# A coupled RWKV layer on eight cores: value products in plain fp32, normalisation moved between engines, contiguous loads

## The diff under test

The v products become plain fp32 products of the loaded weights and the mixed tile; the split parts, their buffers and semaphores go, and the halving of the output weights becomes a factor 2 in the logarithm of the denominator. Tiles 2 to 7 are normalised on GpSimd alone, all four blocks; tile 1 on VectorE alone. The own tile's reciprocal deviation is made on ScalarE as exp(-0.5 ln(var + eps)), its shift on VectorE. The host lays out weights and x so that each partition's data are contiguous, and small weights are joined. On ScalarE the Gelu table, the first columns, the scaling of d_own, store_shares(7) and exponentials(3) and (5) change places. The state tiles, `turned` and `den` get buffers of their own, and the warm-up loop has four turns instead of five.

```diff
-LN_VECTOR = {0: (1, 2, 3, 4), 1: (0, 1, 2)}
-LN_SCALAR = {0: (0,), 1: (3,)}
+LN_VECTOR = {0: (1, 2, 3, 4), 1: (0, 1, 2, 3)}
+LN_SCALAR = {0: (0,), 1: ()}
...
-    x_tiles = x.rearrange("(g s p) c -> g p s c", s=SUB, p=P)
+    x_tiles = x.rearrange("(g p) (s c) -> g p s c", p=P, c=C)
...
-        den = flat(x_all[:, 4, :, :])
+        den = sb("den", M, TN)
...
-        state = [flat(x_all[:, 1 + c, :, :]) for c in range(2)]
-        turned = flat(x_all[:, 3, :, :])
+        turned = sb("turned", M, TN)
+        state = [sb(f"state_{c}", M, TN) for c in range(2)]
...
-        WARM_UP = 5
+        WARM_UP = 4
...
         def ln_scalar(n):
-            return LN_SCALAR.get(n, (3,))
+            return LN_SCALAR.get(n, ())
...
@@ gpsimd
             def reciprocal_deviation(n, a, b):
-
+                pool.wait_ge(s_mv, blocks_until(n))
                 G.tensor_scalar(var_eps[:, n, a:b], meanvar[:, n, a:b, 1], LN_EPS, None, ALU.add).then_inc(s_ve, 1)
-                pool.wait_ge(s_ve, deviations(n) + (a == EDGES))
+                pool.wait_ge(s_power, 2)
+                pool.wait_ge(s_ve, n + 1)
                 G.tensor_tensor(rstd[:, n, a:b], var_eps[:, n, a:b], power[:, a:b], ALU.pow).then_inc(s_rstd, 1)
...
-            def low_part(n):
-                pool.wait_ge(s_vhigh, n)
-                if n > V_LOWS:
-                    pool.wait_ge(s_vp, M * (n - V_LOWS))
-                G.tensor_tensor(low_v(n), mixed_v(n), high_v(n).bitcast(F32), ALU.subtract).then_inc(s_vlow, 1)
...
-            layer_norm(0)
-            layer_norm(1)
+            reciprocal_deviation(0, EDGES, EDGES + 1)
+            reciprocal_deviation(1, 0, SUB)
...
@@ scalar
+            def own_deviation():
+                act.wait_ge(s_power, 2)
+                act.wait_ge(s_mv, SUB)
+                S.activation(log_var[:, :], meanvar[:, 0, 0:SUB, 1], ACT.Ln, bias=eps[:, :]).then_inc(s_logvar, 1)
+                act.wait_ge(s_logvar, 1)
+                S.activation(rstd[:, 0, 0:SUB], log_var[:, :], ACT.Exp, scale=-0.5).then_inc(s_rstd0, 1)
...
-            def high_part(n):
-                act.wait_ge(s_vmix, M * n)
-                if n > V_HIGHS:
-                    act.wait_ge(s_vp, M * (n - V_HIGHS))
-                S.copy(high_v(n), mixed_v(n)).then_inc(s_vhigh, 1)
...
-            S.preload_act_table(ACT.Gelu)
+            own_deviation()
             normalise(0)
...
+            S.preload_act_table(ACT.Gelu)
+            gelu1(0, (0,))
+            gelu1(0, (1,))
...
             S.preload_act_table_set(EXP_LN_SET)
-            act.wait_ge(s_wv, 16)
-            S.copy(w_v_high[:, :, :], w_kvr[:, 1, :, :]).then_inc(s_wvhigh, 1)
             store_shares(3)
-            normalise(4)
-            high_part(1)
             store_shares(4)
-            normalise(5)
-            high_part(2)
             exponentials(1)
             store_shares(5)
-            normalise(6)
-            high_part(3)
             exponentials(2)
             store_shares(6)
-            normalise(7)
-            high_part(4)
-            store_shares(7)
-            high_part(5)
             act.wait_ge(s_mix0, 2 * M)
             for m in range(M):
                 S.activation(d_own[:, m, :], d_own[:, m, :], ACT.Copy, scale=scalar(R_MIX, m)).then_inc(s_rscale, 1)
-            high_part(6)
             exponentials(3)
+            store_shares(7)
             exponentials(4)
-            act.wait_ge(s_wro, 32)
-            S.activation(w_o[:, :, :], w_o[:, :, :], ACT.Copy, scale=0.5).then_inc(s_wo, 1)
-
+            exponentials(5)
             S.preload_act_table(ACT.Gelu)
             global_act(0)
             global_act(1)
             act.wait_ge(s_const, 2)
             global_act(2)
-            high_part(7)
             S.preload_act_table_set(EXP_LN_SET)
-            exponentials(5)
             exponentials(6)
...
-            S.activation(rec[:, :, :], den[:, :, :], ACT.Ln).then_inc(s_ln, 1)
+            S.activation(rec[:, :, :], den[:, :, :], ACT.Ln, scale=2.0).then_inc(s_ln, 1)
...
@@ vector
+            def own_shift():
+                (k,) = ln_scalar(0)
+                dve.wait_ge(s_rstd0, 1)
+                V.scalar_tensor_tensor(out=shift[:, 0, k:k + 1], in0=meanvar[:, 0, k, 0:1], scalar=-1.0,
+                                       in1=rstd[:, 0, k:k + 1], op0=ALU.mult, op1=ALU.mult).then_inc(s_shift0, 1)
...
@@ tensor, project_v
-                    pe.wait_ge(s_vhigh, n)
-                    pe.wait_ge(s_vlow, n)
-                    pe.wait_ge(s_wvlow, 1)
+                    pe.wait_ge(s_wv, 16)
+                    pe.wait_ge(s_vmix, M * n)
...
-                    mm(bank, w_v_low[:, k, columns], high_v(n)[:, k, :], start=(k == 0), stop=False)
-                    mm(bank, w_v_high[:, k, columns], low_v(n)[:, k, :], start=False, stop=False)
-                    last = mm(bank, w_v_high[:, k, columns], high_v(n)[:, k, :], start=False, stop=(k == M - 1))
+                    last = mm(bank, w_kvr[:, 1, k, columns], mixed_v(n)[:, k, :], start=(k == 0), stop=(k == M - 1))
```

More of the change, by code:

```diff
@@ L42, with rwkv_coupled_ffn @@
 NVEC = DIST + PREFIX
-def rwkv_coupled_ffn(nc, x, edges_in, x_own_t, vec, distance_in, wk_t, wv_t, wr_t, wo_t, cn_w1, cn_w2, cn_w3,
-                     cn_w4, gc_w1, gc_w2, gc_w3, out):
-    T, C = x.shape
+def rwkv_coupled_ffn(nc, x, edges_in, x_own_t, vec, distance_in, wk_p, wv_p, wr_p, wo_p, cn_w1_p, cn_rest_p,
+                     gc_p, out):
+    NE, C = edges_in.shape
     M = C // P
-    TN = T // CORES
+    NT = CORES
+    TN = x_own_t.shape[1]
+    T = NT * TN
     SUB = TN // P
     HALF = TN // 2
[L52 to L56, removed]
-    x_tiles = x.rearrange("(g s p) c -> g p s c", s=SUB, p=P)
+    D2 = P
+    D3 = (cn_rest_p.shape[1] - M * D2) - P
+    assert M == 2 and D3 == 64 and SUB * C == 2 * TN and NE == 2 * NT
+    x_tiles = x.rearrange("(g p) (s c) -> g p s c", p=P, c=C)
     out_chunks = out.rearrange("(m p) t -> m p t", p=P)
@@ L72, in rwkv_coupled_ffn @@
         w_c1 = sb("w_c1", M, C)
[L73 to L78, removed]
+        w_crest = sb("w_crest", M * D2 + D3 + P)
+        w_c2 = w_crest[:, 0:M * D2].rearrange("p (k n) -> p k n", n=D2)
+        w_c3 = w_crest[:, M * D2:M * D2 + D3]
+        w_c4 = w_crest[:, M * D2 + D3:M * D2 + D3 + P]
+        w_g = sb("w_g", M * D2 + D3 + P)
+        w_g1 = w_g[:, 0:M * D2].rearrange("p (k n) -> p k n", n=D2)
+        w_g2 = w_g[:, M * D2:M * D2 + D3]
+        w_g3 = w_g[:, M * D2 + D3:M * D2 + D3 + P]
         ident = sb("ident", P)
@@ L101, in rwkv_coupled_ffn @@
         var_eps = sb("var_eps", NT, SUB + 1)
+        eps = sb("eps", 1)
+        log_var = sb("log_var", SUB)
         neg_mean = sb("neg_mean", NT, SUB + 1)
@@ L115, in rwkv_coupled_ffn @@
         mixed = sb("mixed", MIXED, M, TN)
[L116 to L121, removed]
         sums = sb("sums", M, NT + 1)
@@ L201, in rwkv_coupled_ffn @@
         s_negdecay = sem("decay_ready")
-        s_wo = sem("out_weights_halved")
         s_stat = sem("stats_done")
@@ L207, in rwkv_coupled_ffn @@
         s_nm = sem("negative_mean_done")
+        s_logvar = sem("own_variance_log_done")
+        s_rstd0 = sem("own_rstd_done")
+        s_shift0 = sem("own_shift_done")
         s_rstd = sem("rstd_done")
@@ L225, in rwkv_coupled_ffn @@
         s_vmix = sem("v_mix_vector_done")
[L226 to L229, removed]
         s_rscale = sem("r_mix_scaled")
@@ L291, in blocks_until @@
             return sum(blocks(i) for i in range(n + 1))
-        def deviations(n):
-            return n + 1 + (n > 0)
         def ln_vector(n):
@@ L332, in mixed_v @@
             return flat(x_all[:, n, :, :])
[L334 to L338, removed]
         def ring(n, w):
@@ L352, in _, with by_chunk @@
         def _(sp):
-            def by_row(w):
-                return w.rearrange("(k p) n -> p k n", p=P)
+            def by_chunk(w):
+                return w.rearrange("p (k n) -> p k n", k=M)
             def load_x(n):
@@ L362, in _ @@
             load_x(1)
-            sp.dma_start(w_c1[:, :, :], by_row(cn_w1)).then_inc(s_wc1, 16)
-            sp.dma_start(w_kvr[:, 0, :, :], by_row(wk_t)).then_inc(s_wk, 16)
+            sp.dma_start(w_c1[:, :, :], by_chunk(cn_w1_p)).then_inc(s_wc1, 16)
+            sp.dma_start(w_kvr[:, 0, :, :], by_chunk(wk_p)).then_inc(s_wk, 16)
+            sp.dma_start(w_crest[:, :], cn_rest_p).then_inc(s_wc, 16)
             load_x(2)
-            sp.dma_start(w_c2[:, :, :], by_row(cn_w2)).then_inc(s_wc, 16)
-            sp.dma_start(w_c3[:, :], cn_w3).then_inc(s_wc, 16)
-            sp.dma_start(w_c4[:, :], cn_w4).then_inc(s_wc, 16)
+            sp.dma_start(w_kvr[:, 1, :, :], by_chunk(wv_p)).then_inc(s_wv, 16)
             load_x(3)
-            sp.dma_start(w_kvr[:, 1, :, :], by_row(wv_t)).then_inc(s_wv, 16)
             sp.dma_start(distance, distance_in).then_inc(s_dist, 16)
@@ L373, in _ @@
                 load_x(n)
[L374 to L378, removed]
```

(86 more changed lines are left out.)

## What the kernel has to compute

```python
xn = layernorm(x)                       # (x - mean) / sqrt(var + 1e-5)
xx = shift_by_one_token(xn)
k = (xn * mix_k + xx * (1 - mix_k)) @ Wk.T      # likewise v with mix_v, Wv and r with mix_r, Wr

def step(carry, kv):                    # over all 4096 tokens, for each channel
    p, q, o = carry
    no = max(o, u + kt);  A = exp(o - no);  Bc = exp(u + kt - no)
    y = (A * p + Bc * vt) / (A * q + Bc)
    no2 = max(w + o, kt); A2 = exp(w + o - no2); B2 = exp(kt - no2)
    return (A2 * p + B2 * vt, A2 * q + B2, no2), y
s = (sigmoid(r) * wkv) @ Wo.T

gf = global_net(mean of xn over tokens)          # three small layers
out = xn
for _ in range(3):                      # coupling_net: 256 -> 256 -> 128 -> 64 -> 1, gelu, sigmoid
    combined = 0.7 * gf + 0.3 * coupling_net(out)
    out = out + (0.1 + adaptive_range * (combined - 0.5) * 2) * twist(out)
return x + s * silu(out)
```

## The kernel as it stood

| | before |
|---|---|
| time, median of 3 (range) | 124.86 us (119.57 to 125.2) |
| profiled execution: its own time, span of its slowest core | 117.38 us, 115.5 us |
| spans of the 8 cores | 113.8 to 115.5 us |
| mean granted TensorE clock, by core | 0.954 to 0.983 |
| busy PE / DVE / ACT / POOL | 100.0 / 98.4 / 81.5 / 49.6 us |
| DMA packets | 7542, 7.35 MB, 6896 of them under 2 KB |
| chain that ended last, by engine | PE 33%, ACT 31%, DVE 21%, issue 7%, DMA 3%, POOL 1% |

### Its profile

How to read it: one execution, slowest core, us unless ns; L and a number is a source line. 1 busy time by engine, 2 the same in 40 slices (tenths; PEclk the granted TensorE clock), 3 DMA queues, 4 the chain that set the end, 5 groups by cost and what they waited for, 6 DMA issues and landing times.

```text
span 115.5 us, 1367 instructions; the slowest of 8 cores (113.8 to 115.5 us)
## 1 busy us (share of the span) xinstructions
PE 100.0 (87%) x360; PEld 56.7 (49%) x360; DVE 98.4 (85%) x234; ACT 81.5 (71%) x138; POOL 49.6 (43%) x77
## 2 busy tenths in 40 slices
PE   3999999999999979799997999891399999998900
PEld 3996365444555343445464887460145554644300
DVE  0468999999469999995999999999998559999981
ACT  4517694768597999959996899999602299824730
POOL 3362849960488989999791981000000000000000
PEclk9999999999999999999999999999756999999995
DMA  0989996960000000000000000000000002200004
GB/s 20 248 206 353 255 314 205 347 213 0 0 0 9 3 0 0 0 0 0 0 0 0 9 0 0 0 0 0 0 0 0 0 0 81 101 0 0 0 6 176
DMA packets 7542, 7.35 MB, mean 64 GB/s; under 512 B 800, under 2 KB 6896, under 8 KB 7536
## 3 DMA queue, kind: packets, MB, share of 16 engines
q1 hardware_dynamic: 7360, 7.24, 20.8%
q10 hardware_dynamic: 176, 0.04, 0.2%
HBM read 6.75 MB, written 0.52 MB: 63 GB/s over the span
## 4 chain that ended last, share of the span: by engine, by line
PE 33%; ACT 31%; DVE 21%; issue 7%; DMA 3%; POOL 1%; DVEq 0%; ACTq 0%; POOLq 0%
ACT weight L526 6%; PE ps L1039 6%; PE ps L1065 6%; PE ps L1134 5%; PE ps L1020 4%; DVE mixed L727 4%; DVE stats L689 3%; DVE x_all L730 3%; DMA x_all<-x 3%; PE ps L1123 3%; ACT v_high L533 3%; DVE weight L754 2%; ACT mixed L543 2%; ACT xn_stage L543 2%; ACT xn_stage L546 2%
## 5 line engine op out<-in xcount | busy, mean ns | idle before, releaser
L1065 PE MATMUL ps<-mixed,w_kvr 128*128 128x512 f32 x56 | 25.0, 592 | 0.0
L431 POOL TENSOR_TENSOR v_low<-x_all,v_high 128x1024 fp32r<-128x1024 f32 x7 | 17.4, 2498 | 3.1 <-PE ps L1093 3.1
L1065 PEld LDWEIGHTS ps<-mixed,w_kvr 128*128 128x128 f32 x56 | 10.2, 190 | 11.0 <-issue 10.3
L1091 PE MATMUL ps<-v_high,w_v_low 128*128 128x512 f32 x28 | 15.1, 541 | 0.0
L689 DVE BATCH_NORM_STATS2 stats<-x_all 128x6 f32<-128x256 f32 x32 | 11.2, 409 | 4.6 <-DMA x_all<-x 4.6
L727 DVE SCALAR_TENSOR_TENSOR mixed<-ps,vecs,weight 128x512 f32<-128x512 f32 x14 | 10.3, 738 | 2.5 <-ACT weight L491 2.5
L489 ACT ACTIVATE prev_v<-ps,one_minus 128x512 f32<-128x512 f32 x14 | 9.7, 693 | 2.9 <-PE ps L1020 2.8
L1092 PE MATMUL ps<-v_low,w_v_high 128*128 128x512 f32 x28 | 11.4, 408 | 0.0
L1093 PE MATMUL ps<-v_high,w_v_high 128*128 128x512 f32 x28 | 11.4, 408 | 0.0
L1134 PE MATMUL ps<-h,w_c 128*128 128x512 f32 x12 | 7.5, 762 | 4.3 <-ACT h L499 4.3
L1020 PE MATMUL ps<-ident,xn_stage 128*128 128x128 f32 x64 | 9.2, 278 | 2.0 <-DVE x_all L730 1.4
(11 more groups left out here) (143 smaller groups left out, 196.1 us busy)
## 6 DMA issues: line engine op xcount, KB each, us to landing
x_all<-x SPq DMA_DIRECT2D x7, 512.0 KB, 10.1
x_all<-x SPq DMA_DIRECT2D x2, 256.0 KB, 4.0
x_all<-x_own_t SPq DMA_DIRECT2D x1, 512.0 KB, 3.8
out<-h SPq DMA_DIRECT2D x2, 256.0 KB, 2.1
w_c<-cn_w SPq DMA_DIRECT2D x1, 256.0 KB, 7.5
w_kvr<-wk_t SPq DMA_DIRECT2D x1, 256.0 KB, 7.7
w_kvr<-wv_t SPq DMA_DIRECT2D x1, 256.0 KB, 9.4
r_tanh<-distance_in SPq DMA_DIRECT2D x1, 256.0 KB, 7.6
```

What stands on the lines that cost most here:

```text
L431: G.tensor_tensor(low_v(n), mixed_v(n), high_v(n).bitcast(F32), ALU.subtract).then_inc(s_vlow, 1)
L1065: last = mm(ps[:, k_pair(n) + m, :], w_kvr[:, 0, k, columns], mixed[:, ring(n, 0), k, :], start=(k == 0), stop=(k == M - 1))
L1091: mm(bank, w_v_low[:, k, columns], high_v(n)[:, k, :], start=(k == 0), stop=False)
```

## Expected

Bound by TensorE to about 31 us, then VectorE, mostly ScalarE from about 52 to 82 us, then activations and TensorE. 0.8 + 4 + 2.5 - 1 = 6.3 us off 115.5 us, 5.5%: 113 us likeliest, range 109 to 118.5.

## Timing with the edit

The edit saved 3.8% of the run time.

| | before | after |
|---|---|---|
| time, median of 10 executions (range) | 122.21 us (117.5 to 127.13) | 113.82 us (113.38 to 129.01) |
| ratio to before, 95% interval | 1 | 0.9623 [0.9557, 0.969] |
| profiled execution: own time, span of its slowest core | 117.38 us, 115.5 us | 113.75 us, 112.0 us |
| spans of the 8 cores | 113.8 to 115.5 us | 109.8 to 112.0 us |

The kernel became faster by 3.8%.

What follows compares the result with a forecast made beforehand.

Steps and rivals of the forecast that it cites:

- A plain product costs 0.86 us, a split one 0.69, +4.8 us of work: On TensorE, value products: four plain passes at 0.86 us against three split passes at 0.69 us, +4.8 us over 28 steps.
- these 4.8 us fall mostly into idle time: On TensorE: the added 4.8 us of work falls mostly into the 4.34 us idle ahead of the second coupling layer.
- The clock should hold once the idle time is filled, 2.5 us: Second coupling layer on TensorE: without idle time ahead, its granted clock, near half before, should hold, saving 2.5 us.
- 1 us for value products late in the kernel: Late in the kernel, value products standing between net layers on TensorE were to cost 1 us.
- The scan weights start 4 us sooner: On the chain over ScalarE: with casts, halving and GpSimd's subtractions gone, scan weights start about 4 us sooner.
- three casts and the halving, 3.4 us, leave the chain: ScalarE's chain loses three casts of 0.93 to 1.04 us and the output weights' halving, 0.5 us: about 3.4 us.
- GpSimd's subtractions slowed a VectorE subtraction: A VectorE subtraction beside GpSimd's took 3.25 us, its like about 1.2; without GpSimd's, exponents come sooner; no separate size.
- 0.8 us in front from the own deviation on ScalarE: In front: two tiny ScalarE steps replace GpSimd's 1.05 us power and its shift, saving about 0.8 us.
- The rival: Whole kernel: TensorE bounds throughout, idle time moves, the clock falls again, 4.8 us paid in full: 122 us; no own chance.

## Looking back

### Why the prediction was right on the time and wrong in two terms

The kernel took 113.82 us where 113 were forecast, and the ratio is 0.9623 where 5.5% less were forecast: the direction was right, the size about half as large again as what came. The time fitted better than the ratio partly by luck: 113 us is 5.5% off a base of 119.6 us, picked between executions of 117.38 and 125.2 us, and the ratio belongs to a base of 118.3 us. The sum fitted less well than the time: 0.8 + 4 + 2.5 - 1 = 6.3 us were forecast for the terms that came as -0.79 + 2.81 + 2.93 - 1.20 = 3.75 us.

**The main cause.** On the slowest core the gain up to the last VectorE instruction was 3.75 us. Two sources carry it, 2.36 and 1.73 us. ScalarE's way from the last activation of the global net to the scan weights fell from 5.36 to 3.00 us: a cast of the split value products left it (0.94 us; with ScalarE's nine casts and copies put back into the changed kernel, their results unread, it was 3.94 us), and one tile of exponentials moved ahead of the net (1.42 us; with that move alone undone it was 4.42 us). And TensorE no longer idles 4.34 us ahead of the second coupling layer, so its granted clock stays at 2.4 GHz where it had fallen towards 1.2: worth 2.93 us on that core, less 1.20 us for dearer products behind it. Another 0.45 us came ahead of the global net, and 0.79 us were lost in front. Both the shorter way on ScalarE and the dearer products took from the idle time; the products kept split with only ScalarE's way shortened were not tried, so how much of the clock's gain needs the dearer products stays open.

**Step by step.**

- *A plain product costs 0.86 us, a split one 0.69, +4.8 us of work.* Right in the price: two plain products took 1.72 us, and in the last stretch nine of them cost 1.20 us more than nine split ones, 0.13 us each where 0.17 was forecast. The Trainium skill, "FP8 and Floating Point Precision", section TensorE Precision Notes, has true fp32 as four passes through the array; 0.86 us against 0.23 us for one fp32r pass agrees. That these 4.8 us fall mostly into idle time is right too: from the scan weights to the second coupling layer both kernels took 13.50 us, with 4.34 us of idle time ahead of that layer before and none after.
- *The clock should hold once the idle time is filled, 2.5 us.* Right, 2.93 us. The kernel before with nothing but 24 dummy transposes in the idle time kept its clock, and the stretch behind took 27.31 instead of 30.24 us. Idle times of 1.0 to 1.75 us at the same place in four variants did not bring the clock down. By the Trainium skill, "TensorE: Matmul & The Clock Gate", section The HAM clock gate, the slow clock is the idle default and activity releases it; the traces agree in so far as 0.58 was granted after the idle stretch and 1.00 without it.
- *1 us for value products late in the kernel.* Right, 1.20 us.
- *The scan weights start 4 us sooner, since three casts and the halving, 3.4 us, leave the chain.* This step failed in size, and its sum had the wrong terms: 2.81 us came (0.45 ahead of the global net and 2.36 behind it), and the casts and the halving are 0.94 of them. The prediction read the chain of before and took every cast on it for its full duration. But ScalarE's casts ahead of the global net stood just beside TensorE's unbroken row of k and value products. Once they go, ScalarE waits 2.84 us for TensorE there. All nine casts and copies put back cost 0.94 us, not 3.4. Another 1.42 us is the move of a tile of exponentials ahead of the net, which the prediction did not count. The 0.45 us ahead of the net are not the casts, since with them back six of eight cores still took 54.4 us there; what they are stays open.
- *GpSimd's subtractions slowed a VectorE subtraction, so without them the exponents come sooner.* Right in the trace, 3.25 to 1.23 us, but it gained nothing: in both kernels ScalarE, with its exponentials, was done only about 2 us after that instruction. With plain products alone, where the casts and GpSimd's subtractions both went, the way from the global net to the scan weights fell by 0.95 us, the length of the one cast.
- *0.8 us in front from the own deviation on ScalarE.* This step failed in sign on the core that was slowest in both profiles: the first transposes came at 9.90 instead of 9.11 us (over all cores the latest came at 10.10 before and 9.90 after). The mechanism was right. From the start of the statistics of the own tile's second half to the first transposes it took 3.66 us before and 2.82 after. But the prediction gave the contiguous loads no effect, and they delay that second half by 1.6 us on one core of each pair (0 and 1, 2 and 3, ...). Of 20 cores, in the kernel before and three variants, with all loads in rows of at most 1 KB, none read it later than 6.42 us; of 22, in the changed kernel and two variants with its loads, one in each of the 11 pairs read it at 6.84 us or later. The other of the pair gains, down to 7.99 us for its transposes, but the time is that of the slowest core. With tiles 1 to 7 alone back in rows it stayed late (6.75 to 7.70 us); with the own tile alone back in rows it was read by 6.27 us.

The rival, TensorE as the bound all through with the clock falling again, did not happen: the page shows no slice of its clock below 9 tenths until the last two. Its first half came nearer: TensorE now makes up 43% of the chain that ended last.

### What to carry to other kernels

A step on the chain that ended last is worth its duration only up to the next engine that runs unbroken beside it: ahead of the first wait for TensorE, over 6 us of ScalarE casts were free, and the one behind the global net cost its full length. Dearer work on an engine can come free, and can even pay, where it fills an idle time after which that engine's clock would fall. But dummy work does that too: 24 transposes of the identity in the idle time held the clock with the split products kept, and the last stretch was 27.31 us against 28.51 with plain ones. Where the slowest core is what counts, look at a change of loads on both cores of a pair.

### What the runs showed of the hardware

- Larger pieces per partition did not bring the first load sooner. With 2 KB pieces the own tile's second half split the pairs, one core at 4.8 to 5.4 us and the other at about 7.0 in the changed kernel; with 1 KB rows both were at 4.6 to 6.4 us. The next load was the other way round: tile 1, on the cores at full clock where VectorE had to wait for it, was first read at 8.39 to 8.98 us with all loads contiguous (7 cores) and at 9.04 to 10.28 us with all in rows (5 cores). By the Trainium skill, "HBM Reference", section Specifications (TRN2), the two cores of a pair share the bandwidth of one memory domain. That would fit one core winning over the other, but no run here ran one core of a pair alone, so why the row size decides stays open.
- The fall of TensorE's clock after the same idle time cost 1.6 us on some cores and 2.9 us on others within one execution; without the fall the cores differ by 0.02 us at most (27.30 to 27.32 us in the kernel before with the idle time filled, 28.50 to 28.51 in the changed kernel).
- The length of an idle time alone did not decide whether the clock fell. Ahead of the first transposes, 2.50, 2.61, 2.80, 3.02 and 3.06 us (the changed kernel, and it with a tile of exponentials or the casts put back) left it at 1.00 from 12 to 16 us, while 1.99 us (plain products alone) and 2.69 and 2.85 us (tiles 1 to 7 in rows) were followed by 0.65, 0.57 and 0.50. From the first transposes to the global net these last three cores took 55.7 to 56.9 us, where the changed kernel took 54.4 to 54.6; part of it is a wait for tile 1.
- 24 transposes of the identity in a row took 2.78 us, 0.12 us each, where the 36 of the warm-up loop took 6.19 us, 0.17 us each, though the rows give a granted clock of 1.00 for both. Why stays open.
